# A tiled audio-tower kernel: the set-up in another order, expert gathers summed choice by choice, and 338 products with the identity in TensorE's waits

## The chip, the cores and the metric

The kernel runs on one core of a Trainium2 chip. Its time is the device time of one execution in microseconds. Before the change three runs took 1350.69, 1353.42 and 1354.23 us; the median is 1353.42 us. The profile shows another execution, which took 1348.17 us.

## The reference, cut to what matters

The input is 32 series of 750 steps with 32 features. Windows of 16 steps, taken every 8, give 92 tokens a series, and a linear map with bias makes 128 features of each. Then come two layers; each has an attention part and a feed-forward part, with a layer norm before it.

```python
h = tok(x)                      # (32, 92, 128): patches @ W.T + b
# layer 0, attention: two highway steps, then similarity attention and two gates
t = relu(x @ tW[i] + tb[i]);  c = sigmoid(x @ cW[i] + cb[i]);  x = t*c + x*(1-c)
A = relu(s1 + s2 + (x*w3) @ x.T + ab);  att = softmax(A) @ x
out = sigmoid(concat @ frW + frb) * inputs + sigmoid(concat @ ffW + ffb)**2
# layer 0, feed-forward: product keys. 8 heads, 16 best of 64 keys in either half,
# the 16 best of the pair sums, softmax, the experts that they name
q  = layernorm(x @ Wq.T + bq);  s0, s1 = l2norm(q halves) @ l2norm(keys).T
out = sum over heads and choices of w * gelu(x . down[i]) * up[i]
# positions are added; layer 1, attention: plain softmax attention with Wq, Wk, Wv
# layer 1, feed-forward: 2 shared experts, and the 4 best of 16 routed experts
```

The output is the sum of all residual parts, 32 x 92 x 128 in float32. All that is told here is in float32 unless a row says f16.

## The kernel before, in words

The 32 series form 8 groups of 4 series, 368 tokens each. The tokens of a group are cut into three sub-tiles of 128, 128 and 112. Each engine has its own program, and all programs are written from one timetable: the time line is cut into ticks, a turn is S = 496 ticks, and the tables PE_AT, ACT_AT, DVE_AT and POOL_AT (lines 91 to 125) give each step its tick within the turn. Group g does a step g turns later than group 0. The ticks set only the order of the instructions on an engine; real waiting is done by semaphores. TensorE, VectorE, ScalarE and GpSimd work through their lists in order, so an instruction that waits holds all behind it.

One group passes through some 1600 ticks, so three to four groups are in flight, and the first turns hold less work than the later ones: turn 0 has group 0 alone, up to its keys. The shared experts of group g start S*(g+2)+95, and the routed experts of a block of groups S*(last+2)+218. From there routed tiles are spread between the other steps (lists UPS and DOWNS).

Set-up runs ahead of the first tick. SyncE issues all first loads in one list (lines 476 to 525): the first group's x, the identity, 16 loads of small rows, L0_tok_W, L0_ffn_Wq, then weights. TensorE waits for all loads counted on const_in (line 581), transposes the rows into bank B0, tok_W into B1 and Wq into B2, and waits until ScalarE has copied tok_W out (lines 582 to 590). ScalarE writes cols, identW, hcols and wtokT (lines 1203 to 1209). VectorE waits for the weights, takes the key norms and centres wqcT and bqc (lines 1512 to 1526), and GpSimd scales the keys (lines 1044 to 1051).

Group 0 then goes: patch_pieces (two transposing steps with a ScalarE copy after each), patch_product (8 instructions), embedded on ScalarE, which writes hAT with a bias from cols, ln_in, token_stats on VectorE, ln on GpSimd, norm_tokens, ln_back, normed, four gated steps, scores, softmax, probs_times_values, two gates, combine, the second norm, queries, turn_queries, half_squares, key_scores, and first_keys on VectorE. A float32 product is two instructions of TensorE in the trace (the helper mm, line 575), a transpose one (the helper tr, line 579).

The routed experts of a block write their results to ys_dram. For each group 12 gathers on GpSimd (fetch, lines 1131 to 1141) bring back 3 sub-tiles times 4 choices, all counted on one semaphore g_in; add_routed on VectorE (lines 1796 to 1810) waits for all 12 and then makes 12 multiply-adds, choice by choice. gbuf holds one group, so the first gather of the next group waits for the sums of this one. Bank DN[1] is used in the set-up and, from turn 3 on, for transposed routed tokens (turn_x).

Of the kernel before, what the change touches and what calls it, by code (L numbers as in the profile page):

```python
# [24 lines left out]
NSUB = len(SUBS)  # L25
# [64 lines left out]
ADD_LAG = 12  # L90
PE_AT = dict(
# [104 lines left out]
for _bl in range(NBLK):  # L196
# [21 lines left out]
def build(nc, a, out):  # L218
    ctx = ExitStack()
    with ctx:  # L220
# [3 lines left out]
        def sem(name):  # L224
# [151 lines left out]
                                                   sem("peer_in"))  # L376
        setup_v, setup_p, setup_pe, setup_a, v_set = (sem("setup_v"), sem("setup_p"), sem("setup_pe"),
# [6 lines left out]
                              sem("g_in"))  # L384
# [76 lines left out]
        def _(sp):  # L461
# [15 lines left out]
            const(ident[:, :], a["c_ident"])  # L477
# [12 lines left out]
            const(act_raw[:, 0:4, :], a["L0_tok_W"].rearrange("d (j k) -> d j k", k=128))  # L490
# [58 lines left out]
            def keep_tiles(x):  # L549
# [4 lines left out]
                if t == 0 and bl >= 2:  # L554
                    sp.wait_ge(g_in, 16 * XDMAS * (BLOCKS[bl - 2][-1] + 1))
# [17 lines left out]
        def _(pe):  # L573
# [7 lines left out]
            pe.wait_ge(const_in, N_CONST[0])  # L581
            tr(B0[:, 0:NROWS], rows[:, :]).then_inc(setup_pe, 1)
# [349 lines left out]
            for tick in range(FIRST, TICKS):  # L932
# [94 lines left out]
        def _(pool):  # L1027
# [17 lines left out]
            pool.wait_ge(setup_v, 1)  # L1045
            pool.tensor_tensor(kn[:, :], kn[:, :], nhalf[0:PK, 0:2], ALU.pow).then_inc(setup_p, 1)
            pool.wait_ge(setup_p, 2)
            for i in range(2):
                ins = pool.tensor_tensor(keys2[:, 2 * i:2 * i + 2, :], keys[:, 2 * i:2 * i + 2, :],
                                         spread(kn, PK, 2, HALF), ALU.mult)  # L1050
            ins.then_inc(setup_p, 1)
# [79 lines left out]
            def fetch(g, i):  # L1131

                (s, k), bl = divmod(i, TOPK), BLOCK_OF[g]
                n = SUBS[s][1]
                if i == 0:
                    for r in range(2):
# [4 lines left out]
                                        bass.IndirectOffsetOnAxis(slot[0:n, bl % 2, u, k:k + 1], 0)).then_inc(g_in, 16)  # L1141
# [25 lines left out]
            for tick in range(FIRST, TICKS):  # L1167
# [5 lines left out]
                for i in range(2):  # L1173
                    if (g := at(f"ln_a{i}")) is not None:
                        ln(A, g, i)
                    if (g := at(f"ln_b{i}")) is not None:
# [25 lines left out]
        def _(ae):  # L1202
            ae.wait_ge(setup_pe, 1)
            ae.copy(cols[:, :], B0[:, 0:NROWS])
            ae.mul(identW[:, :], ident[:, :], WSCALE)
            ae.mul(hcols[:, :], B0[:, 0:NROWS], 0.5).then_inc(setup_a, 1)
            ae.wait_ge(setup_pe, 2)
            ae.copy(wtokT[:, :, :].rearrange("p j d -> p (j d)"), B1[:, :]).then_inc(setup_a, 1)
            ae.wait_ge(setup_a, 2)
# [205 lines left out]
            for tick in range(FIRST, TICKS):  # L1415
# [8 lines left out]
                if (g := at("embedded")) is not None:  # L1424
                    embedded(g)
# [78 lines left out]
        def _(dve):  # L1504
            chain = [0]

            def set_link(ins):
# [5 lines left out]
            dve.wait_ge(wts_in, N_WTS[0])  # L1513
            set_link(dve.tensor_tensor(sq[0:PK, 0:2 * HALF], keys[:, 0:2, :].rearrange("p c k -> p (c k)"),
                                       keys[:, 0:2, :].rearrange("p c k -> p (c k)"), ALU.mult))
            set_link(dve.tensor_reduce(kn[:, :], sq[0:PK, 0:2 * HALF].rearrange("p (c k) -> p c k", k=HALF), AX, ALU.add))
            dve.tensor_scalar(kn[:, :], kn[:, :], 1e-24, None, ALU.max).then_inc(setup_v, 1)
# [442 lines left out]
```

## Time and profile before

| | |
|---|---|
| three timed runs | 1350.69, 1353.42, 1354.23 us |
| the profiled execution | 1348.17 us, span 1346.3 us |
| TensorE busy (PE) | 1101.7 us, 82% |
| VectorE busy (DVE) | 924.7 us, 69% |
| ScalarE busy (ACT) | 657.1 us, 49% |
| GpSimd busy (POOL) | 737.2 us, 55% |
| mean granted TensorE clock | 0.855 |

How to read it: times are microseconds from the span's start. PE is TensorE's products, PEld its weight loads, SPq SyncE's queue of transfer issues. In a row of the timeline the first number is the start, the second the time that the instruction or the run of equal instructions took; "x8" is how many there were, and the bracket is how long the engine stood idle ahead of it and which engine's work ended that. PEclk is the granted clock of TensorE as a share of 2.4 GHz; it has two levels, 1.00 and 0.50 (1.2 GHz), so a mean of 0.75 is half the time at either.

### The profile page before, as it was taken

The page shows a single profiled execution, that of the slowest core. Times are in us where ns is not written, and L with a number is a line of the kernel's source. Part 1 is how long each engine was busy: PE and PEld are TensorE (multiplying, and loading weights), DVE is VectorE, ACT ScalarE, POOL GpSimd, SP SyncE. Part 2 cuts the span into 40 slices and gives each one's busy share as a digit, 9 for nine tenths or more (in the row PEclk, how much of TensorE's full clock was granted, in tenths as well). Part 3 has the DMA queues.
Part 4 walks back from the last instruction along what each step waited for, and adds up shares of the span by engine and source line. Part 5 has one row for each costly group of instructions (what it writes and reads, how often), then busy time and mean ns, then how long its engine had stood idle before and what let it go on. Part 6 is the DMA issues. An engine that isn't in the chain of part 4 may idle for free.

```text
span 1346.3 us, 24865 instructions
## 1 busy us (share of the span) xinstructions
PE 1101.7 (82%) x7523; PEld 864.1 (64%) x7523; DVE 924.7 (69%) x5871; ACT 657.1 (49%) x1656; POOL 737.2 (55%) x927
## 2 busy tenths in 40 slices
PE   3567678787788898899887988898978998997992
PEld 2334454565456777677666766777766787986882
DVE  1139986997798778977898599858993699613011
ACT  1233214442534467456644466656544674674561
POOL 1026134511567367146778773347787887666753
PEclk8566559685968898989898989998988999997996
DMA  4600000000002334143314543144146564765792
GB/s 104 184 0 10 3 1 1 12 1 1 1 11 83 110 105 137 41 126 109 92 58 120 152 126 96 57 138 114 57 133 186 162 192 154 239 207 152 246 301 75
DMA packets 96654, 137.91 MB, mean 102 GB/s; under 512 B 9285, under 2 KB 71176, under 8 KB 96520
## 3 DMA queue, kind: packets, MB, share of 16 engines
q0 software_dynamic: 30336, 100.85, 24.3%
q1 hardware_dynamic: 66184, 35.47, 9.4%
q8 instruction: 60, 0.98, 0.3%
q14 instruction: 74, 0.61, 0.2%
HBM read 112.76 MB, written 23.53 MB: 101 GB/s over the span
## 4 chain that ended last, share of the span: by engine, by line
DVE 35%; PE 29%; POOL 19%; issue 7%; ACT 6%; DMA 3%; SPq 0%; POOLq 0%; DVEq 0%; ACTq 0%
PE bank L575 26%; POOL gbuf L1140 5%; DVE idx L1625 4%; POOL wbuf L1164 3%; PE bank L579 3%; POOL xs_dram L1154 3%; DVE idx L1607 3%; DVE sc L1613 3%; DVE hot L1675 3%; DVE cand L1637 2%; DVE top L1619 2%; DVE hot L1682 1%; DMA wbuf<-in_c_experts_dram,wrow 1%; DVE best L1634 1%; DVE cand L1646 1%
## 5 line engine op out<-in xcount | busy, mean ns | idle before, releaser
L1401 ACT ACTIVATE hid<-bank,wbuf 128x128 f32<-128x128 f32 x672 | 192.8, 380 | 73.2 <-PE bank L575 72.8
L575 PE MATMUL bank<-xTs,wbuf 128*128 128x128 f32 x1344 | 197.3, 294 | 8.6 <-DMA wbuf<-in_c_experts_dram,wrow 8.0
L1164 POOL DMA_INDIRECT wbuf<-in_c_experts_dram,wrow x168 | 170.8, 1017 | 59.8 <-issue 33.8
L575 PE MATMUL bank<-wbuf,hid 128*128 128x128 f32 x1344 | 188.6, 286 | 6.7 <-ACT ybuf L1413 5.1
L575 PEld LDWEIGHTS bank<-xTs,wbuf 128*128 128x128 f32 x1344 | 179.0, 206 | 23.0 <-issue 13.9
L575 PEld LDWEIGHTS bank<-wbuf,hid 128*128 128x128 f32 x1344 | 173.0, 201 | 12.9 <-ACT hid L1401 6.3
L1154 POOL DMA_INDIRECT xs_dram<-xtok,slot x96 | 101.7, 1059 | 35.6 <-issue 27.1
L1140 POOL DMA_INDIRECT gbuf<-ys_dram,slot x96 | 94.1, 980 | 46.7 <-issue 39.2
L1804 DVE SCALAR_TENSOR_TENSOR otile<-gbuf,wk,otile 128x128 f32<-128x128 f32 (+1 forms) x96 | 33.2, 400 | 102.6 <-DMA gbuf<-ys_dram,slot 101.8
L1547 DVE BATCH_NORM_STATS2 bn<-bank 128x6 f32<-128x128 f32 (+1 forms) x96 | 22.2, 286 | 103.7 <-PE bank L579 103.3
L1129 POOL TENSOR_TENSOR cw_<-cw_,zr 128x432 f32<-128x432 f32 (+1 forms) x24 | 24.8, 1034 | 97.9 <-DVE zr L1657 97.7
L1625 DVE FIND_INDEX8 idx<-top,sc 128x8 uint16<-128x64 f32 (+1 forms) x384 | 75.1, 217 | 0.0
L1607 DVE FIND_INDEX8 idx<-top,sc 128x8 uint16<-128x64 f32 (+1 forms) x384 | 75.1, 217 | 0.0
L1613 DVE MATCH_REPLACE8 sc<-top,sc 128x64 f32<-128x64 f32 (+1 forms) x384 | 74.9, 209 | 0.0
L575 PEld LDWEIGHTS bank<-hot 96*128 96x128 f16 x1472 | 57.3, 110 | 23.5 <-DVE hot L1682 22.3
L1102 POOL TENSOR_TENSOR inv<-inv,nhalf 128x16 f32<-128x16 f32 (+1 forms) x24 | 70.4, 2934 | 2.0
L575 PE MATMUL bank<-hot 96*128 96x64 f16 x1472 | 59.2, 210 | 13.3 <-DVE hot L1682 13.1
L575 PE MATMUL bank<-keysBD,qnT 128*128 128x256 f32 (+1 forms) x192 | 64.1, 465 | 4.1 <-ACT nrm L1321 2.7
L1675 DVE TENSOR_SCALAR hot<-pi 96x256 f16<-96x256 int16 (+1 forms) x384 | 66.1, 252 | 0.0
L575 PE MATMUL bank<-hnT,dnT 128*128 128x368 f32 x128 | 58.7, 544 | 4.4 <-ACT act L1300 4.4
L1078 POOL TENSOR_TENSOR early<-early,arec 92x368 f32<-92x368 f32 x8 | 6.4, 797 | 101.3 <-DVE arec L1577 101.2
L1085 POOL TENSOR_TENSOR act<-act,blockmask 128x1472 f32<-128x1472 f32 x16 | 52.7, 3296 | 16.5 <-ACT act L1300 16.5
(266 smaller groups left out, 2679.0 us busy)
## 6 DMA issues: line engine op xcount, KB each, us to landing
xbuf<-xs_dram SPq DMA_DIRECT2D x39, 256.0 KB, 4.6
ys_dram<-ybuf SPq DMA_DIRECT2D x39, 256.0 KB, 2.8
xs_dram<-gbuf SPq DMA_DIRECT2D x2, 2432.0 KB, 16.2
xin<-in_x_dram SPq DMA_DIRECT2D x8, 372.0 KB
wbuf<-in_c_experts_dram,wrow POOLq DMA_INDIRECT x168, 5.1
xs_dram<-xtok,slot POOLq DMA_INDIRECT x96
gbuf<-ys_dram,slot POOLq DMA_INDIRECT x96
w<-in_L_ffn_se_w_dram SPq DMA_DIRECT2D x2, 512.0 KB
```

The source lines that it names most:

```text
L575: return pe.matmul(o, lhsT, rhs, start=start, stop=stop)
L579: return pe.transpose(o, src, ident[0:n, 0:n])
L1085: pool.tensor_tensor(v, v, blockmask[:, :].unsqueeze(1).broadcast_to([128, (q1 - q0) * N // 8, 8]), ALU.mult).then_inc(act_masked, 1)
L1102: pool.tensor_tensor(inv[0:n, k % 2, :], inv[0:n, k % 2, :], nhalf[0:n, :], ALU.pow).then_inc(n_inv, 1)
L1140: pool.indirect_dma_start(gbuf[0:n, s, k, :], None, ys_dram[bl % 2], bass.IndirectOffsetOnAxis(slot[0:n, bl % 2, u, k:k + 1], 0)).then_inc ...
L1154: pool.indirect_dma_start(xs_dram[bl % 2], bass.IndirectOffsetOnAxis(slot[0:n, bl % 2, u, k:k + 1], 0), xtok[0:n, g % 2, s, :], None).then ...
L1164: pool.indirect_dma_start(wbuf[:, r % RING, :], None, a["c_experts"], bass.IndirectOffsetOnAxis(wrow[:, bl % 2, t:t + 1], 0)).then_inc(w_i ...
L1401: ins = ae.activation(hid[:, k % 3, f, :], UP[k % 2][:, 128 * f:128 * f + 128], ACT.Gelu, bias=bias)
L1607: ins = dve.max_index(idx[0:n, r, c, 0:8], top[0:n, r, c, 0:8], sc[0:n, r, c, :])
L1613: ins = dve.match_replace(sc[0:n, r, c, :], top[0:n, r, c, 0:8], sc[0:n, r, c, :], TAKEN)
L1625: ins = dve.max_index(idx[0:n, r, c, 8:16], top[0:n, r, c, 8:16], sc[0:n, r, c, :])
L1675: dve.tensor_scalar(ph[:, 0:n // 4, p, :], pi[:, 0:w].rearrange("p (g t) -> p g t", t=8), float(p), None, ALU.is_equal)
```

## The change

Four edits.

1. First loads. The identity and L0_tok_W are issued second and third and have a semaphore of their own, first_in; the 16 loads of rows come after them.
2. Set-up order. TensorE first transposes tok_W; the transposes of the rows and of Wq (setup_rows) stand behind the first patch product. ScalarE copies only wtokT ahead of the first tick; cols, hcols and identW (setup_cols) stand just ahead of the first embedded. VectorE's set-up (setup_first) stands behind the first token_stats, and GpSimd's scaling of the keys (setup_keys) behind the first ln.
3. Gathers. A group's 12 gathers are issued choice by choice instead of sub-tile by sub-tile, with a semaphore for each choice; add_routed waits for a choice just ahead of its three multiply-adds. Three other waits on g_in become four waits each (keep_tiles, places) with the same meaning.
4. Fills. The table FILL names 72 places in TensorE's list, up to tick 1602, and how many products of the identity with itself (128x128, written to DN[1] and never read) stand there: 126 in turn 0 (92 of them ahead of the first queries), 103 in turn 1 and 109 from tick 992 on. Each stands just ahead of a step that waits for another engine.

```diff
+FILL = [(26, 19), (28, 2), (32, 2), (79, 15), (113, 2), (114, 2), (120, 8), (129, 2), (153, 8), (164, 2), (173, 3), (210, 12), (213, 2), (226, 2), (229, 2), (259, 9), (362, 3), (378, 2), (384, 8), (400, 2), (424, 3), (483, 5), (486, 2), (487, 9), (504, 2), (522, 1), (524, 2), (528, 2), (536, 2), (558, 4), (609, 2), (610, 2), (613, 14), (625, 2), (639, 3), (660, 2), (669, 3), (706, 17), (709, 2), (722, 2), (724, 1), (751, 10), (755, 1), (776, 9), (828, 6), (880, 3), (968, 5), (979, 2), (983, 4), (1000, 13), (1024, 2), (1032, 2), (1054, 4), (1071, 3), (1106, 2), (1107, 2), (1202, 8), (1205, 2), (1218, 2), (1220, 5), (1247, 10), (1272, 9), (1324, 6), (1376, 3), (1464, 6), (1475, 2), (1479, 4), (1496, 13), (1520, 2), (1540, 5), (1546, 2), (1602, 2)]
...
+FILL_AT = {t: i for i, (t, n) in enumerate(FILL)}
...
             load_x(0)
-            const(ident[:, :], a["c_ident"])
+            sp.dma_start(ident[:, :], a["c_ident"]).then_inc(first_in, 16)
+            sp.dma_start(act_raw[:, 0:4, :], a["L0_tok_W"].rearrange("d (j k) -> d j k", k=128)).then_inc(first_in, 16)
...
-            const(act_raw[:, 0:4, :], a["L0_tok_W"].rearrange("d (j k) -> d j k", k=128))
...
-            pe.wait_ge(const_in, N_CONST[0])
-            tr(B0[:, 0:NROWS], rows[:, :]).then_inc(setup_pe, 1)
+            pe.wait_ge(first_in, 32)
             for j in range(4):
                 ins = tr(B1[:, 128 * j:128 * j + 128], act_raw[:, j, :])
             ins.then_inc(setup_pe, 1)
-            for j in range(4):
-                ins = tr(B2[:, 128 * j:128 * j + 128], act_raw[:, 4 + j, :])
-            ins.then_inc(setup_pe, 1)
-
-            pe.wait_ge(setup_a, 2)
+
+            pe.wait_ge(setup_a, 1)
+
+            def setup_rows():
+
+                pe.wait_ge(const_in, N_CONST[0])
+                tr(B0[:, 0:NROWS], rows[:, :]).then_inc(setup_pe, 1)
+                for j in range(4):
+                    ins = tr(B2[:, 128 * j:128 * j + 128], act_raw[:, 4 + j, :])
+                ins.then_inc(setup_pe, 1)
...
                 if (g := at("product")) is not None:
                     patch_product(g)
+                    if g == 0:
+                        setup_rows()
...
+                if (i := FILL_AT.get(tick)) is not None:
+                    for _ in range(FILL[i][1]):
+                        mm(DN[1][:, 0:128], ident[:, :], ident[:, :])
...
-                (s, k), bl = divmod(i, TOPK), BLOCK_OF[g]
+                (k, s), bl = divmod(i, NSUB), BLOCK_OF[g]
...
-                                        bass.IndirectOffsetOnAxis(slot[0:n, bl % 2, u, k:k + 1], 0)).then_inc(g_in, 16)
+                                        bass.IndirectOffsetOnAxis(slot[0:n, bl % 2, u, k:k + 1], 0)).then_inc(g_in[k], 16)
...
             ae.wait_ge(setup_pe, 1)
-            ae.copy(cols[:, :], B0[:, 0:NROWS])
-            ae.mul(identW[:, :], ident[:, :], WSCALE)
-            ae.mul(hcols[:, :], B0[:, 0:NROWS], 0.5).then_inc(setup_a, 1)
-            ae.wait_ge(setup_pe, 2)
             ae.copy(wtokT[:, :, :].rearrange("p j d -> p (j d)"), B1[:, :]).then_inc(setup_a, 1)
-            ae.wait_ge(setup_a, 2)
+
+            def setup_cols():
+                ae.wait_ge(setup_pe, 2)
+                ae.copy(cols[:, :], B0[:, 0:NROWS])
+                ae.mul(hcols[:, :], B0[:, 0:NROWS], 0.5)
+                ae.mul(identW[:, :], ident[:, :], WSCALE).then_inc(setup_a, 1)
+                ae.wait_ge(setup_a, 2)
...
                 if (g := at("embedded")) is not None:
+                    if g == 0:
+                        setup_cols()
                     embedded(g)
...
-                dve.wait_ge(g_in, 16 * XDMAS * (g + 1))
                 dve.wait_ge(wk_done, bl + 1)
                 for k in range(TOPK):
+                    dve.wait_ge(g_in[k], 16 * NSUB * (g + 1))
...
                         token_stats(A, g, i)
+                        if g == 0 and i == 0:
+                            setup_first()
```

setup_first on VectorE and setup_keys on GpSimd hold the same instructions as lines 1513 to 1526 and 1045 to 1051 did.

## Rows read from the trace of the kernel before

**Rows 1.** The page, part 2: VectorE busy and clock, in tenths, 40 slices.

```profile
DVE  1139986997798778977898599858993699613011
...
PEclk8566559685968898989898989998988999997996
```

**Rows 2.** The windows: length, busy us (instructions) of each engine, clock, DMA share, GB/s.

```profile
24.50:66.90 42.40, 23.46 (x57) 11.82 (x58) 6.29 (x13) 9.55 (x24) 2.27 (x5) 0.50 0.58 163
70.90:76.50 5.60, 4.95 (x7) 1.50 (x7) 0.00 (x0) 0.50 (x2) 0.00 (x0) 0.50 0.00 0
90.60:214.40 123.80, 89.65 (x431) 56.29 (x431) 100.73 (x669) 34.36 (x72) 43.13 (x60) 0.64 0.01 4
214.40:344.50 130.10, 102.55 (x564) 69.97 (x564) 107.84 (x712) 51.16 (x109) 44.30 (x68) 0.76 0.01 4
```

**Rows 3.** The timeline, start of the kernel.

```profile
7.25 0.35 SPq L470 DMA_DIRECT2D act<-in_L_tok_W_dram  x1
...
12.89 1.97 PE L579 MATMUL bank<-ident,act 128*128 128x128 f32 x8
...
13.07 0.31 ACT L1205 ACTIVATE identW<-ident 128x128 f32<-128x128 f32 x1
...
14.04 0.59 ACT L1208 COPY wtokT<-bank 128x512 f32<-128x512 f32 x1 [0.58 <-PE bank L579]
...
14.68 0.88 PE L579 MATMUL bank<-ident,xin 93*128 93x93 f32 x4
...
17.62 4.43 PE L575 MATMUL bank<-early,wtokT 128*128 128x368 f32 x8 [0.56 <-ACT early L1227]
...
22.09 0.57 ACT L1232 ACTIVATE hAT<-bank,cols 128x368 f32<-128x368 f32 x1 [4.52 <-PE bank L575]
...
22.71 0.55 PE L579 MATMUL bank<-ident,hAT 128*128 128x128 f32 x3 [0.66 <-ACT hAT L1232]
```

**Rows 4.** The windows, 5 to 6 us.

```profile
5.00:6.00 1.00, 0.00 (x0) 0.00 (x0) 0.00 (x0) 0.00 (x0) 0.00 (x0) 1.00 0.20 63
```

**Rows 5.** The timeline, TensorE in turn 0 at the half clock.

```profile
27.38 0.88 PE L579 MATMUL bank<-ident,early 128*128 128x128 f32 x3 [4.12 <-ACT early L1240]
...
28.90 1.57 PE L575 MATMUL bank<-early,tw 128*128 128x368 f32 x2 [0.65 <-ACT early L1250]
...
67.98 1.97 PE L579 MATMUL bank<-ident,act 128*128 128x128 f32 x8
...
72.42 2.07 PE L575 MATMUL bank<-wqcT,hnT 128*128 128x512 f32 x2 [0.56 <-ACT hnT L1250]
```

**Rows 6.** The timeline, TensorE at the full clock, later.

```profile
214.43 1.13 PE L575 MATMUL bank<-wqcT,hnT 128*128 128x512 f32 x2 [0.35 <-ACT sc L1329]
...
267.68 0.78 PE L575 MATMUL bank<-early,tw 128*128 128x368 f32 x2
...
585.46 1.06 PE L575 MATMUL bank<-wbuf,hid 128*128 128x128 f32 x8
```

**Rows 7.** The timeline, TensorE idle ahead of a step (bracket).

```profile
35.11 1.59 PE L575 MATMUL bank<-early,tw 128*128 128x368 f32 x2 [2.38 <-DVE early L1560]
...
53.37 0.82 PE L579 MATMUL bank<-ident,early 92*92 92x92 f32 x4 [3.76 <-POOL early L1078]
...
80.63 1.11 PE L579 MATMUL bank<-ident,qc 128*128 128x128 f32 x4 [4.14 <-DVE qc L1594]
```

**Rows 8.** The windows, and the chain of waits (start, us), 195 to 215 us.

```profile
195.00:215.00 20.00, 18.30 (x104) 11.78 (x103) 4.71 (x11) 4.37 (x8) 5.03 (x4) 0.74 0.00 1
...
202.62 7.96 PE bank L575 x26
```

**Rows 9.** The timeline, gathers and their sums.

```profile
1209.62 0.95 POOL L1140 DMA_INDIRECT gbuf<-ys_dram,slot  x1 [4.40 <-DVE otile L1804]
...
1337.77 0.93 POOL L1140 DMA_INDIRECT gbuf<-ys_dram,slot  x1 [0.31 <-issue]
1340.20 3.61 DVE L1804 SCALAR_TENSOR_TENSOR otile<-gbuf,wk,otile 128x128 f32<-128x128 f32 x12 [43.44 <-DMA gbuf<-ys_dram,slot]
```

More of the change, by code:

```diff
@@ L383, in build @@
         x_ld, ys_out, g_in = ([sem(f"x_ld{i}") for i in range(2)], [sem(f"ys_out{i}") for i in range(2)],
-                              sem("g_in"))
+                              [sem(f"g_in{i}") for i in range(TOPK)])
         rt_mask, rt_count, rt_tiles, rt_rank, rt_slots, rt_pick, rt_rows = (
@@ L554, in keep_tiles @@
                 if t == 0 and bl >= 2:
-                    sp.wait_ge(g_in, 16 * XDMAS * (BLOCKS[bl - 2][-1] + 1))
+                    for landed in g_in:
+                        sp.wait_ge(landed, 16 * NSUB * (BLOCKS[bl - 2][-1] + 1))
                 sp.wait_ge(dn_out, b + 1)
@@ L1044, in _, with setup_keys @@
             pool.wait_ge(setup_p, 1)
[L1045 to L1051, printed above, removed]
+            def setup_keys():
+                pool.wait_ge(setup_v, 1)
+                pool.tensor_tensor(kn[:, :], kn[:, :], nhalf[0:PK, 0:2], ALU.pow).then_inc(setup_p, 1)
+                pool.wait_ge(setup_p, 2)
+                for i in range(2):
+                    ins = pool.tensor_tensor(keys2[:, 2 * i:2 * i + 2, :], keys[:, 2 * i:2 * i + 2, :],
+                                             spread(kn, PK, 2, HALF), ALU.mult)
+                ins.then_inc(setup_p, 1)
             links = [0]
@@ L1175, in _ @@
                         ln(A, g, i)
+                        if g == 0 and i == 0:
+                            setup_keys()
                     if (g := at(f"ln_b{i}")) is not None:
@@ L1512, in _, with setup_first @@
             dve.wait_ge(setup_p, 1)
[L1513 to L1517, printed above, removed]
[L1519 to L1526 removed]
+            def setup_first():
+                dve.wait_ge(wts_in, N_WTS[0])
+                set_link(dve.tensor_tensor(sq[0:PK, 0:2 * HALF], keys[:, 0:2, :].rearrange("p c k -> p (c k)"),
+                                           keys[:, 0:2, :].rearrange("p c k -> p (c k)"), ALU.mult))
+                set_link(dve.tensor_reduce(kn[:, :], sq[0:PK, 0:2 * HALF].rearrange("p (c k) -> p c k", k=HALF), AX, ALU.add))
+                dve.tensor_scalar(kn[:, :], kn[:, :], 1e-24, None, ALU.max).then_inc(setup_v, 1)
+                dve.wait_ge(setup_pe, 3)
+                set_link(dve.tensor_copy(wqcT[:, :], B2[:, :]))
+                for t in (wqcT, bqc):
+                    set_link(dve.tensor_reduce(bqm[:, :], heads(t, 128), AX, ALU.add))
+                    set_link(dve.tensor_scalar(bqm[:, :], bqm[:, :], 1.0 / QD, None, ALU.mult))
+                    set_link(dve.tensor_tensor(heads(t, 128), heads(t, 128), spread(bqm, 128, H, QD), ALU.subtract))
+                dve.sem_inc(setup_v, 1)
+                dve.tensor_scalar(merge16[:, :, :], merge[:, :, :], 1.0 / WSCALE, None, ALU.mult)
             links = [0]
@@ L1758, in places @@
                 if bl > 1:
-                    dve.wait_ge(g_in, 16 * XDMAS * (BLOCKS[bl - 2][-1] + 1))
+                    for landed in g_in:
+                        dve.wait_ge(landed, 16 * NSUB * (BLOCKS[bl - 2][-1] + 1))
                 dve.tensor_copy(tend[:, :], B0[0:E, 4:8])
@@ L1823, in _ @@
                         token_stats(A, g, i)
+                        if g == 0 and i == 0:
+                            setup_first()
                     if (g := at(f"gated{i}")) is not None:
```

9 lines of the change are left out of this document (1 added, 8 removed).

## The prediction

> **What bounds the kernel now.** First the slices of the page [rows 1]. From the fourth slice on VectorE is mostly at 7 to 9 tenths; in slices 2 and 3 it is at 1. The clock of TensorE is 5 to 6 tenths in slices 2 to 6, that is at 1.2 GHz most of the time, and 8 to 9 tenths later. So the kernel has a head in which a single group runs alone and each engine waits for the one before it, a part of some three turns where VectorE is near its limit and TensorE often slow, and a long rest with more routed work. The windows by turn give sizes [rows 2]. From 24.5 to 90.6 us no two engines work on different things to speak of: what counts is the length of the chain. In the turn from 90.6 to 214.4 VectorE is busy 100.7 of 123.8 us, in the next 107.8 of 130.1. VectorE therefore leaves 23 and 22 us a turn that a faster TensorE can at most win, and most of these lie in one place: from 195 to 215 us VectorE is busy 4.7 of 20 us and TensorE 18.3, at a mean clock of 0.74 [rows 8].
>
> **Term 1, the start.** Before, TensorE begins at 12.7 us when the last constant is in, and its first patch step at 14.68; hAT is complete at 22.09 + 0.57 = 22.66 [rows 3]. After, it needs the identity and tok_W alone. They are issued right behind x, but x is narrow: in the window from 5 to 6 us only 0.20 of the 16 DMA engines' time is used, at 63 GB/s [rows 4], so three engines carry x, and its 372 KB take 5.9 us, to about 8.5 us. What of the identity and tok_W falls to these three engines (3/16 of 320 KB, 60 KB at 63 GB/s, 1 us) stands behind x if each engine keeps its order. I take 9.8 us; the other end is 7 us (not held by x: issued some 4.5 us earlier than its 7.25, and from there to its use were 5.6 us, with other loads in between [rows 3]). The Trainium skill, DMA: Bandwidth & Descriptors, "Why a DMA increments its semaphore by 16 and not by 1", says that such a transfer is spread over the largest number up to 16 that divides the slowest dimension of both sides; for 93 rows that is three, and by it the later end holds; the share of 0.20 agrees.
>
> Then four transposes, half of the eight that took 1.97 [rows 3], 1.0 us; ScalarE's copy 0.6; so at 11.5 us the 19 fills begin. At this point x is in: nothing hides these fills, they stand on the path. A fill is two instructions of 128 columns. Eight transposes of one such instruction each took 1.97 us at the half clock, 0.22 apiece after the first [rows 5], so 0.44 us a fill; at the full clock eight instructions of 128 columns took 1.06, 0.11 apiece after the first [rows 6], so 0.22. All slow would be 8.4 us, all fast 4.2. The clock rises somewhere in between: before, the first product's eight instructions, 4.43 us without a pause, were still slow, and the three transposes behind them, at 22.71, took 0.55 us against 0.88 for the three at 27.38 [rows 3, 5]. So I take two thirds of the fills as slow: 6.5 us, end at 18.0. From there the way to hAT took 22.66 - 14.68 = 7.98 us, of it 0.88 x 2 + 4.43 = 6.2 on TensorE. At the full clock TensorE's part is 0.55 of it (the ratio is worked out below), 3.4, so 5.2 us; and the rows' transpose and the three small steps of ScalarE (identW's took 0.31 [rows 3], I put 0.25 for each of the four) now lie between the product and embedded, 1.0 us. That makes hAT at 24.2, against 22.7: +1.5 us. Ends: data at 7 us, -1.3; all fills slow and the rest slow too, 11.5 + 8.4 + 8.0 + 1.0 = 28.9, +6.2. What is late next if the fills were not there would be x itself, at about 8.5 to 9.5.
>
> The first slices of the page print the clock as full although TensorE had done nothing; yet the eight transposes at 12.89 took the same 1.97 us as those at 67.98, which lie in a window of 0.50 [rows 3, 5, 2]. So the durations decide, and the kernel starts slow. The Trainium skill, TensorE: Matmul & The Clock Gate, "What's actually happening", says the same of the default state, at 1.2 GHz. By the printed clock the fills would cost 4.2 us and hAT be there at 21.9, which would make this term -0.8.
>
> VectorE's set-up is moved behind the first statistics: some 5 us of work, now in a stretch in which VectorE is busy 6.3 of 42.4 us and GpSimd 2.3 [rows 2], so it and GpSimd's keys are hidden. TensorE's transposes of Wq (1 us) run while ScalarE makes cols. Each costs nothing; uncovered they would be 5, 1 and 1 us. The constants, in before 12.89 [rows 3], are in time for setup_rows at 21 us.
>
> **Term 2, the chain of turn 0.** From 24.5 to 66.9 and from 70.9 to 76.5 us TensorE is busy 23.5 + 4.95 = 28.4 us, all at a clock of 0.50 [rows 2], and every one of these steps is waited for. The same steps at the full clock: the highway pair 1.57 against 0.78, the query pair 2.07 against 1.13 [rows 5, 6]; with the fixed part at the end of each that is a ratio of 0.50 to 0.55, and I take 0.55. Fully fast saves 12.8 us. Will it be fast? The fills ahead of the waits nearly close them: 15 ahead of ln_back, 3.3 us in a gap of 4.12 [rows 5]; 8 twice, 1.8 in gaps of 2.38; 12, 2.6 in 3.76 [rows 7]; pairs, 0.44 in 0.65. They end before the step that they precede may start, so they cost nothing at the full clock. Behind the queries there is no fill, and TensorE waits 4.14 us there [rows 7], more than in any filled place: I expect the clock to fall there, so nothing is counted from turn_queries to the first key scores. For lapses elsewhere I take off a tenth: -11.5. Ends: 0 and -15.2 (also the rest to 90.6 us).
>
> **Term 3, turns 1 to 3.** In the place from 195 to 215 us [rows 8] the chain runs on TensorE: queries 4.1 us and the later part of the layer norm 0.9 at the half clock, turn_queries 1.1, and the first of 7.96 us of expert products. At the full clock the queries lose 1.9, the norm 0.35, the transposes 0.4, and four to six expert products at 0.3 each 1.5: -4.2 each in turns 1 and 2 (from 325 to 345 us the clock and busy times are the same, 0.75 and 18.3). Turn 3 has it fast already. Outside this place VectorE has some 6 us of idle time a turn; a quarter of it, -1.5 each, and -1 in turn 3, whose fills end early. Overfull waits are hidden by VectorE there. Sum -12.4; ends 0 (VectorE hides it all) and -25.
>
> **Term 4, gathers.** The last gather starts at 1337.77, all twelve sums 1340.20 to 1343.81, 3.61 us [rows 9]. After, nine of them lie beside the last gathers and three are left: -2.7. In the middle GpSimd waits 4.40 us for the sums of a group before it may gather the next [rows 9]; that is 2.7 shorter each time, but weights and TensorE stand elsewhere: -1. Ends -2.0 and -8. The stores follow as before.
>
> **Sum.** +1.5 - 11.5 - 12.4 - 3.7 = -26.1. Against the profiled execution (span 1346.3, time 1348.2) that is 1322; this execution is 5.3 us below the median of the three timed runs. The difference applied to the median 1353.4 gives 1327, my forecast. The later turns begin relative to the earlier ones, and no transfer in them is tied to the clock on the wall, so a gain in the head is kept.
>
> **The rivals.**
> - *Warm, but VectorE hides it.* Term 3 is 0 to -2, the rest stands: 1339. For it: VectorE is at 9 tenths in many slices [rows 1]. Against: the place of rows 8, where it is idle three quarters.
> - *Warm everywhere.* The fills hold the clock over the 4.14 us too and the start costs nothing: -1 - 15 - 21 - 4 = -41, 1312. For it: few waits are left unfilled. Against: the unfilled one is the longest.
> - *The fills cost more than they bring; slower.* If the clock rises too late or falls in each wait, each fill is 0.44 us and the batches overrun: 15 by 2.5, 8 twice by 1.1, 12 by 1.5, 9 by 1.6, the pairs and threes by 2 in all, 9.9 us in turn 0, and the start +6.2; gathers -3.7: +12, 1366. It decides when less than a third of the filled stretch is at the full clock. Against: filled TensorE works without a pause of a microsecond, and steadily busy stretches in the trace are followed by the full clock.
> - *The fills do nothing to the clock and take no place either* (the clock does not count them): as the last, in part, 1350 to 1366.
>
> **How the numbers follow.** Forecast 0.58 (own range 1318 to 1337), VectorE hides it 0.19, warm everywhere 0.15, slower 0.05, no effect 0.03. The range from 1310 to 1345 holds 0.85 of it, with the bounds of the start and of term 3. A difference of 0.3%, 4 us, is about what a measurement of this kernel can tell from none. Faster by more: 0.92; within: 0.03; slower: 0.05.
>
> **What would show it.** Right: the clock tenths of slices 2 to 6 at 8 or 9, and half again just behind the first queries; hAT at about 24 us; first_keys of group 0 at 80 instead of 90.6, of group 1 near 200; the last sums in a group of three of 0.9 us. Wrong: 19 fills over by 16 us (start too dear), windows of 0.50 between 25 and 65 us (no clock), or turn 1 still 123 us from first_keys to first_keys (VectorE hides it), and a longer turn from turn 3 on, which nothing here forecasts.

## The result, and the profile after

The changed kernel took 1321.1 us (median of four runs, 1319.75 to 1322.86), the kernel before in the runs beside it 1352.1 us. The ratio is 0.9773 with a 95% interval from 0.9748 to 0.9798, so 31 us were saved where 26 were forecast. The profiled execution took 1320.7 us, its span is 1318.9; against the profiled execution of the kernel before, 1348.2 us, that is 27.4 us less.

The page, part 2, of the kernel after: the busy tenths of VectorE and the clock tenths in 40 slices.

```profile
DVE  1259969995999499949998599858894599623001
...
PEclk9979989898987999999799989998988989998997
```

Against [rows 1] the clock is up from the first slice that counts; the 7 in the third slice, from 66 to 99 us, holds most of the one lapse of turn 0. The windows of the kernel after, with the columns of [rows 2]:

```profile
26.30:60.00 33.70, 29.23 (x195) 23.33 (x194) 11.63 (x29) 9.54 (x24) 3.75 (x9) 1.00 0.69 199
60.00:82.20 22.20, 13.23 (x40) 7.85 (x38) 2.21 (x7) 6.50 (x15) 6.37 (x8) 0.62 0.00 0
82.20:199.50 117.30, 95.13 (x673) 73.41 (x673) 100.99 (x673) 34.91 (x73) 43.15 (x60) 0.93 0.02 5
199.50:329.00 129.50, 112.57 (x736) 85.15 (x734) 108.91 (x721) 52.11 (x111) 45.13 (x71) 0.88 0.01 4
```

The first window is turn 0 from just behind the first statistics to ahead of the second layer norm: the clock is 1.00 where it was 0.50. TensorE is busier than before only because the fills count as work. The second window is the queries and key scores of group 0, at 0.62. The third window runs from the first keys of group 0 to those of group 1: 117.3 us, where the kernel before took from 90.6 to 215.1, 124.5 us with VectorE busy for 101.4. VectorE is as busy as it was, 101 us, so its idle part shrank from 23 to 16.

The start, from the timeline of the kernel after (start, length, as in [rows 3]):

```profile
9.94 1.11 PE L585 MATMUL bank<-ident,act 128*128 128x128 f32 x4 [9.94 <-DMA act<-in_L_tok_W_dram]
...
11.73 6.71 PE L581 MATMUL bank<-ident 128*128 128x128 f32 x38 [0.67 <-ACT wtokT L1222]
...
18.27 0.49 PE L585 MATMUL bank<-ident,xin 93*128 93x93 f32 x4
...
20.42 2.74 PE L581 MATMUL bank<-early,wtokT 128*128 128x368 f32 x8
...
23.86 0.57 ACT L1252 ACTIVATE hAT<-bank,cols 128x368 f32<-128x368 f32 x1
...
24.86 3.51 PE L581 MATMUL bank<-ident 128*128 128x128 f32 x30
...
29.31 0.54 PE L585 MATMUL bank<-ident,early 128*128 128x128 f32 x3 [0.93 <-ACT early L1260]
...
30.49 0.86 PE L581 MATMUL bank<-early,tw 128*128 128x368 f32 x2 [0.19 <-ACT early L1270]
```

The four transposes begin at 9.94 us; the 38 instructions of the 19 fills take 6.71 us; the first patch step starts at 18.27; the product takes 2.74 instead of 4.43 us; hAT is complete at 24.43. Behind it 30 instructions of fills end at 28.4 and ln_back starts at 29.31, so that wait is covered and not overrun. The highway pair is at 0.86 instead of 1.57 us [rows 5].

How far each stage is ahead of the kernel before, by the start of the same VectorE instruction (the sum of squares, of sub-tile 0 of each group), in us. For groups 0 to 7 they start in the kernel before at 77.2, 198.0, 328.6, 463.2, 597.4, 736.8, 879.3 and 1028.9:

| kernel | g0 | g1 | g2 | g3 | g4 | g5 | g6 | g7 | last sum ends |
|---|---|---|---|---|---|---|---|---|---|
| after | -8.8 | -14.2 | -17.0 | -19.7 | -19.7 | -18.9 | -18.6 | -19.0 | 1316.4 (before 1343.8), -27.4 |

Three quarters of the lead is there when group 3 begins, it is then kept over 600 us of full turns, and 8 us more come between group 7 and the end. These are readings of one execution of each kernel. Up to hAT the runs below with the same start differ from this one by up to 1.4 us, so a lead is good to some 2 us.

### The profile page after: what moved, and what is told of

Read it like the earlier page. It is cut to its first block, busy times and chain, and to the rows that moved or that the text cites. A ratio compares the mean times of both kernels' runs of the same rounds, so it can differ in the third digit from the quotient of the medians.

```text
span 1318.9 us, 26246 instructions
## 1 busy us (share of the span) xinstructions
PE 1121.2 (85%) x8199; PEld 912.3 (69%) x8199; DVE 925.1 (70%) x5871; ACT 656.2 (50%) x1656; POOL 736.4 (56%) x927
## 3 DMA queue, kind: packets, MB, share of 16 engines
q8 instruction: 65, 1.06, 0.3%
## 4 chain that ended last, share of the span: by engine, by line
DVE 43%; PE 27%; POOL 13%; issue 7%; ACT 5%; DMA 3%; SPq 0%; POOLq 0%; DVEq 0%; ACTq 0%
PE bank L581 25%; DVE idx L1648 4%; POOL gbuf L1156 4%; DVE hot L1698 4%; DVE sc L1636 4%; DVE idx L1630 4%; POOL wbuf L1180 3%; DVE cand L1660 2%; PE bank L585 2%; DVE top L1642 2%; DMA wbuf<-in_c_experts_dram,wrow 2%; DVE hot L1705 2%; POOL xs_dram L1170 2%; DVE cand L1669 2%; DVE hot L1702 2%
## 5 line engine op out<-in xcount | busy, mean ns | idle before, releaser
L581 PEld LDWEIGHTS bank<-ident 128*128 128x128 f32 x676 | 92.3, 209 | 10.6 <-issue 4.0
L581 PE MATMUL bank<-ident 128*128 128x128 f32 x676 | 96.9, 294 | 0.7 <-ACT wtokT L1222 0.7
L1698 DVE TENSOR_SCALAR hot<-pi 96x256 f16<-96x256 int16 (+1 forms) x384 | 66.2, 251 | 0.0
L581 PEld LDWEIGHTS bank<-hot 96*128 96x128 f16 x1472 | 50.5, 103 | 22.6 <-DVE hot L1705 21.2
L581 PE MATMUL bank<-hot 96*128 96x64 f16 x1472 | 52.6, 201 | 15.4 <-DVE hot L1705 15.1
L581 PE MATMUL bank<-keysBD,qnT 128*128 128x256 f32 (+1 forms) x192 | 60.5, 445 | 4.7 <-ACT nrm L1341 2.4
## 6 DMA issues: line engine op xcount, KB each, us to landing
xs_dram<-gbuf SPq DMA_DIRECT2D x2, 2432.0 KB, 15.8
```

The lines of the kernel that those rows point to most:

```text
L581: return pe.matmul(o, lhsT, rhs, start=start, stop=stop)
L1698: dve.tensor_scalar(ph[:, 0:n // 4, p, :], pi[:, 0:w].rearrange("p (g t) -> p g t", t=8), float(p), None, ALU.is_equal)
```

## The experiments

Each run has the kernel before beside it on the same chip, and the ratio is to that. The changed kernel has 0.9773. The chips differ: the kernel before took 1352.1 us beside the changed kernel, 1348.8 beside e1 to e4, 1350.6 beside e5 to e8 and 1353.7 beside e9 to e11. A difference of medians between two rows can therefore be up to 5 us off what the ratios give, and where the two disagree both are told.

| run | what it is | median us | ratio, 95% interval |
|---|---|---|---|
| e1 | changed, no fills | 1341.0 | 0.9930 (0.9909 to 0.9951) |
| e2 | changed, old gathers | 1327.6 | 0.9838 (0.9791 to 0.9886) |
| e3 | changed, without the 19 first fills | 1317.9 | 0.9766 (0.9702 to 0.9829) |
| e4 | changed, old set-up | 1323.0 | 0.9814 (0.9764 to 0.9864) |
| e5 | changed, fills in turn 0 alone | 1335.2 | 0.9883 (0.9857 to 0.9909) |
| e6 | changed, the wait behind the queries filled | 1319.4 | 0.9766 (0.9737 to 0.9794) |
| e7 | early products instead of the 19 | 1316.8 | 0.9734 (0.9699 to 0.9768) |
| e8 | e6 and e7 together | 1312.1 | 0.9706 (0.9678 to 0.9733) |
| e9 | changed, fills of turns 1 to 3 doubled | 1324.6 | 0.9785 (0.9757 to 0.9812) |
| e10 | before, fills alone | 1326.9 | 0.9815 (0.9790 to 0.9840) |
| e11 | e8 with 28 early products | 1311.0 | 0.9689 (0.9673 to 0.9705) |

### Taking the parts out one at a time

**No fills.**

```diff
-FILL = [(26, 19), (28, 2), ...]
+FILL = []
```

> The changed kernel with an empty fill table (set-up order and gathers stay). My theory (the fills raise TensorE's clock, and the 19 first ones stand on the path): the first patch step starts at 11.7 us instead of 18.3, hAT is complete at about 20.7 instead of 24.4 us (-3.7), the clock is 0.50 from 25 to 85 us, the chain of turn 0 is some 10 us longer and turns 1 to 3 some 11 us: 1338 to 1340 us. Rival 1 (the gain is the new set-up order and the gathers, the clock in the head does not matter): 1317 to 1322. Rival 2 (the late turns also depend on the fills): above 1345.

Measured 1341.0 us, ratio 0.9930: of the 2.27% that the whole change brings, 1.6% goes with the fills. The timeline of this run:

```profile
12.84 0.88 PE L585 MATMUL bank<-ident,xin 93*128 93x93 f32 x4 [0.68 <-ACT wtokT L1222]
...
15.72 5.27 PE L581 MATMUL bank<-early,wtokT 128*128 128x368 f32 x8 [0.56 <-ACT early L1247]
...
21.76 0.57 ACT L1252 ACTIVATE hAT<-bank,cols 128x368 f32<-128x368 f32 x1
```

The first patch step starts at 12.84, 5.4 us earlier than with the fills, and hAT is complete at 22.33, 2.1 us earlier and not 3.7 as expected: the slow clock eats the rest (the eight instructions of the product, all at the half clock, took 5.27 us, against 2.74), and tok_W came 1.1 us later in this run, at 11.05. The first keys of group 0 come at 90.0 us, as before. The rival that the new order alone brings the gain is out.

**Fills alone.** The kernel before with the fill table and the lines that read it, nothing else of the change.

```diff
+                if (i := FILL_AT.get(tick)) is not None:
+                    for _ in range(FILL[i][1]):
+                        mm(DN[1][:, 0:128], ident[:, :], ident[:, :])
```

> The kernel before with the fill table alone; old set-up, old gathers. If the three parts add up (fills some 20 us by the run without them, gathers 6, set-up 2): 1329 to 1330. If the gathers' 6 us need the other parts or the fills bring less alone: 1333 or more.

1326.9 us, 0.9815: the fills alone bring 1.85%, some 2 us more than expected. With 0.7% for the two other parts alone (e1) that is 2.55% against the 2.27% of all; the parts add up within the intervals.

**Old gathers.**

```diff
-                (k, s), bl = divmod(i, NSUB), BLOCK_OF[g]
+                (s, k), bl = divmod(i, TOPK), BLOCK_OF[g]
...
+                dve.wait_ge(g_in, 16 * XDMAS * (g + 1))
...
                 for k in range(TOPK):
-                    dve.wait_ge(g_in[k], 16 * NSUB * (g + 1))
```

> The changed kernel with the gathers of before (sub-tile by sub-tile, one semaphore, all 12 waited for). My theory after seeing the changed trace: 2.5 us at the end (nine of twelve sums beside the last gathers) and some 4 us between the gathers of groups 5 and 6, where GpSimd waits for the sums of group 5: 1327 to 1328, with the first gather of group 6 nearly 10 us after the last of group 5, as before (5.8 in the changed kernel). Rival 1 (the term as predicted, 2.7 + 1): 1325. Rival 2 (the 4 us are an accident of the clock and the order of the weights): only 2.5 us, 1323.5.

1327.6 us against 1321.1, 6.5 us by the medians and 8.8 by the ratios: the prediction had 3.7 for this part. The intervals overlap by a little (0.9791 to 0.9886 against 0.9748 to 0.9798). There is a second pair that differs in the gathers alone: the fills alone (e10, old gathers) and the run with the old set-up below (e4, new gathers). It gives 3.9 us by the medians and nothing by the ratios, 0.9815 against 0.9814. So the times leave the size of this part open between 0 and 9 us, and the traces are the better witness. The place in the middle, first in this run and then in the kernel after (GpSimd's last gather of group 5, VectorE's sums, GpSimd's first gather of group 6):

```profile
1179.27 0.94 POOL L1155 DMA_INDIRECT gbuf<-ys_dram,slot  x1 [0.30 <-issue]
...
1183.60 3.61 DVE L1826 SCALAR_TENSOR_TENSOR otile<-gbuf,wk,otile 128x128 f32<-128x128 f32 x12 [5.55 <-DMA gbuf<-ys_dram,slot]
...
1188.00 0.95 POOL L1155 DMA_INDIRECT gbuf<-ys_dram,slot  x1 [3.24 <-DVE otile L1826]
```

```profile
1178.69 1.05 POOL L1156 DMA_INDIRECT gbuf<-ys_dram,slot  x1 [0.30 <-issue]
...
1182.71 0.90 DVE L1828 SCALAR_TENSOR_TENSOR otile<-gbuf,wk,otile 128x128 f32<-128x128 f32 x3 [1.39 <-DMA gbuf<-ys_dram,slot]
...
1184.52 0.94 POOL L1156 DMA_INDIRECT gbuf<-ys_dram,slot  x1 [0.30 <-issue]
```

With the old gathers the last one is issued at 1179.27, the twelve sums start at 1183.60, and the next group's first gather at 1188.00, 8.7 us later. With the new ones only three sums are left at 1182.71 and the next gather is issued at 1184.52, 5.8 us behind 1178.69. That is 2.9 us in the place where the prediction put 1. The last block's first gather of the kernel after is 25 us ahead of the kernel before, where groups 6 and 7 began 19 us ahead; with the old gathers it is 21.6 ahead, where they began 20.6 and 20.4 ahead. At the end, in the kernel after:

```profile
1304.21 0.88 DVE L1828 SCALAR_TENSOR_TENSOR otile<-gbuf,wk,otile 128x128 f32<-128x128 f32 x3 [36.52 <-DMA gbuf<-ys_dram,slot]
...
1308.01 0.88 DVE L1828 SCALAR_TENSOR_TENSOR otile<-gbuf,wk,otile 128x128 f32<-128x128 f32 x3 [2.93 <-DMA gbuf<-ys_dram,slot]
...
1311.68 0.88 DVE L1828 SCALAR_TENSOR_TENSOR otile<-gbuf,wk,otile 128x128 f32<-128x128 f32 x3 [2.80 <-DMA gbuf<-ys_dram,slot]
1312.87 0.93 POOL L1156 DMA_INDIRECT gbuf<-ys_dram,slot  x1 [0.30 <-issue]
1315.52 0.88 DVE L1828 SCALAR_TENSOR_TENSOR otile<-gbuf,wk,otile 128x128 f32<-128x128 f32 x3 [2.96 <-DMA gbuf<-ys_dram,slot]
```

Nine sums run beside the gathers, three follow the last. From the last gather's start (1312.87) to the end of the last sum (1316.40) there are 3.5 us, before 6.0 (1337.77 to 1343.81) [rows 9]: 2.5 us. So 5.4 us are seen in two places. All other traces agree: with the old gathers the two stretches took 8.3 to 9.8 and 6.0 to 6.2 us (three kernels), with the new ones 5.8 to 7.0 and 3.4 to 3.6 (ten kernels). In the second pair, e10 and e4, it is 2.3 and 2.7 us less. Some 5 us is what the traces show.

**Old set-up.** The fills and the new gathers stay, the first transfers and the order of the set-up are those before.

```diff
-            pe.wait_ge(first_in, 32)
+            pe.wait_ge(const_in, N_CONST[0])
+            tr(B0[:, 0:NROWS], rows[:, :]).then_inc(setup_pe, 1)
```

> The kernel before with the fills and the new gathers, but the first transfers and the set-up in the old sequence. My theory: the constants are in at 12.7, the first patch step starts behind the 19 fills at about 21 us, the new order saves the path 2.9 us of waiting for constants and costs it 1 us behind the product: 1323 to 1324. Rival (set-up order is worth nothing, or VectorE's set-up ahead of the statistics blocks now that TensorE is faster): 1321 or 1327 and more.

1323.0 us, ratio 0.9814 against 0.9773: the new order is worth 1.9 us by the medians and 5.5 by the ratios, but the intervals (0.9764 to 0.9864 here) overlap, and the pair e2 and e10, which differs in the set-up alone, gives the opposite sign by the ratios (0.9838 with the new order, 0.9815 with the old). By time it is not shown. In the head of the trace it is: the first patch step starts at 20.78 and hAT is complete at 26.33 us, 1.9 us later than after the change; in the five kernels with the new order and all 19 first fills hAT is complete at 24.43 to 25.80, in the two with the old order and these fills at 26.33 and 28.49. It does not last: group 3 begins 20.9 us ahead of the kernel before with the old order (e4) and 19.7 with the new. That the new order shortens the whole kernel is not shown.

### What the first 19 fills cost and buy

```diff
-FILL = [(26, 19), (28, 2), ...]
+FILL = [(28, 2), ...]
```

> The changed kernel without the 19 fills at tick 26; all other 319 stay. My theory: they stand on the path for 6.5 us and buy the clock early; without them the first patch step starts at 11.7 us, its work runs at the half clock until about 18 us, hAT is complete at 20 to 21 us instead of 24.4, and the following fills raise and hold the clock: 1317 to 1318. Rival (without the 19 the clock rises only after the steps of turn 0 have run slow, because each wait is only part filled at the half clock and the batches overrun): 1322 to 1332, with a clock of 0.50 in most of 25 to 60 us.

```profile
12.10 0.88 PE L585 MATMUL bank<-ident,xin 93*128 93x93 f32 x4 [0.68 <-ACT wtokT L1222]
...
15.22 2.77 PE L581 MATMUL bank<-early,wtokT 128*128 128x368 f32 x8
...
18.70 0.57 ACT L1252 ACTIVATE hAT<-bank,cols 128x368 f32<-128x368 f32 x1
```

Without them the patch step starts at 12.10 and is slow, but the clock was up by the product (2.77 us), and hAT is complete at 19.27, 5.2 us earlier than with them; the clock of the window from 25 to 60 us is 1.00 here too. The first keys come at 76.4 instead of 82.2 us in the profiled execution. In time the four runs lie from 1309.4 to 1322.9, median 1317.9, 0.9766: the 19 are not needed in the runs seen, and the time is not told apart from the changed kernel's (3.2 us less by the medians, 0.9 by the ratios). What the spread of 13 us comes from, one profiled execution cannot say.

**Products ahead of the data.** TensorE multiplies a tile of zeros while it waits for tok_W, and the 19 are gone.

```diff
+WARM = 20
...
+            pe.wait_ge(setup_p, 1)
+            for _ in range(WARM):
+                mm(DN[1][:, 0:128], keysBD[:, 0:128], keysBD[:, 128:256])
             pe.wait_ge(first_in, 32)
```

> The 19 fills at tick 26 are taken away; instead TensorE makes 20 products of a zeroed tile (keysBD, ready at 2.3 us) while it waits for tok_W. All other fills stay. My theory (the 19 stand on the path because they begin only when the data is in): the 20 end before 10 us, the clock is up by then, the first patch step starts at 11.5 us instead of 18.3 and hAT is complete at 17.5 to 18 instead of 24.4: 1314 to 1315. Rival 1 (work ahead of the data does not raise the clock, or zeros do not): hAT at 19.5, as without the 19 fills, 1317. Rival 2 (next constants or weights are late then): hAT early, but the first highway step not before 24 us.

The timeline, and then three windows of the same run:

```profile
2.36 7.46 PE L582 MATMUL bank<-keysBD 128*128 128x128 f32 x40 [2.36 <-POOL t L1061]
...
10.10 0.66 PE L586 MATMUL bank<-ident,act 128*128 128x128 f32 x4 [0.28 <-DMA act<-in_L_tok_W_dram]
```

```profile
8.00:38.00 30.00, 25.46 (x165) 19.63 (x163) 8.69 (x23) 8.27 (x18) 2.77 (x7) 1.00 0.55 149
38.00:42.00 4.00, 4.00 (x22) 3.75 (x21) 1.41 (x4) 1.16 (x8) 0.39 (x1) 0.61 1.15 348
...
56.00:76.00 20.00, 12.88 (x30) 7.66 (x31) 2.17 (x6) 5.17 (x12) 5.02 (x4) 0.50 0.02 6
```

The 40 instructions lie from 2.36 to 9.82 us, in the wait; tok_W's transposes start at 10.10 already fast (0.66 against 1.11 us), and hAT is complete at 17.64, 6.8 us earlier than in the changed kernel. Zeros raise the clock as well. Yet the first keys come at 76.7, only 5.5 us earlier, and the time is 1316.8 instead of 1314: the clock fell for a while at 39 us and again from 56 to 76 us (0.50), where the changed kernel still had it up until 64 us. Part of the lead was lost again to the clock.

### The wait behind the queries

```diff
-FILL = [..., (259, 9), (362, 3), ...]
+FILL = [..., (259, 9), (332, 15), (339, 5), (362, 3), ...]
...
-                        mm(DN[1][:, 0:128], ident[:, :], ident[:, :])
+                        mm((UP if tick < 345 and tick > 300 else DN)[1][:, 0:128], ident[:, :], ident[:, :])
```

> The changed kernel with 20 more fills (15 at tick 332 and 5 at tick 339, written to UP[1]) in the one long wait of turn 0 that has none, behind the queries of group 0, where the changed trace shows the clock falling at 64.4 us for 17 us. My theory: the clock stays up there, turn_queries, half_squares and the key scores are 2.3 us shorter and first_keys of group 0 comes at about 80 instead of 82.2; kept to the end: 1319. Rival (the clock falls all the same, as half_squares gives it little to do): 1321 to 1322, first_keys at 82 or later.

In the changed kernel the queries of group 0 and what follows them read so:

```profile
62.75 0.53 PE L585 MATMUL bank<-ident,early 128*128 128x128 f32 x3 [2.39 <-ACT early L1260]
...
63.84 1.80 PE L581 MATMUL bank<-wqcT,hnT 128*128 128x512 f32 x2 [0.55 <-ACT hnT L1270]
...
65.57 2.07 PE L581 MATMUL bank<-bqc,ones 1*128 1x512 f32 x2
...
71.78 1.12 PE L585 MATMUL bank<-ident,qc 128*128 128x128 f32 x4 [4.14 <-DVE qc L1617]
```

The first query product was slow in part (1.80 us) and the second in full (2.07 us, as in [rows 5]), TensorE waited 4.14 us, and the transposes behind it took 1.12 us. So the clock was down, but it had fallen at 64.2 us, ahead of that wait and not in it. What stood before the fall is the layer norm ahead of the queries: from 60 to 64 us TensorE was busy 1.06 of 4 us, with a wait of 2.39 us ahead of ln_back (the first line) that has no fill either; the table has none behind tick 259 and ahead of tick 362. With the 20 fills the window there is

```profile
60.00:80.00 20.00, 16.23 (x82) 12.10 (x82) 2.43 (x9) 6.20 (x14) 6.55 (x8) 0.83 0.00 1
```

0.83 where the changed kernel had 0.60 from 60 to 80 us, and the first keys come at 80.27 instead of 82.15 us. The clock did not stay up, as was expected: it fell at 65.0 us, again behind a stretch with little work (busy 1.16 of 4 us from 61 to 65), but it was back at 71.8 instead of 81.2 us. A run with fills ahead of ln_back was not made. The time is 1319.4, ratio 0.9766: 1.9 us in the trace, too little to be told from 0.9773 in time.

Both together:

> Both: 20 products of a zeroed tile while TensorE waits for tok_W in place of the 19 fills, and the 20 more fills behind the queries of group 0. If the two gains add up: 1312 to 1313. If the rivals of both hold: 1317 and more.

1312.1 us, ratio 0.9706 (0.9678 to 0.9733), clear of the changed kernel's interval: 9 us, where e7 alone gave 5 and e6 alone 1 by the ratios. In that run TensorE waited 2.03 us behind the 20 early products for tok_W, and the clock fell at 13 us. So the last run has 28:

> As the run with early products and filled gap, with 28 early products instead of 20: there TensorE waited 2.03 us behind the last of them for tok_W and the clock fell for 3.4 us at 13.1 us. If 28 close that wait, the clock stays up, hAT is complete at 18 instead of 19.6: 1310 to 1312. Rival (28 at the half clock take 12 us in a run in which the clock rises late, and delay the first transposes): 1312 to 1315.

```profile
2.37 9.30 PE L582 MATMUL bank<-keysBD 128*128 128x128 f32 x56 [2.37 <-POOL t L1061]
...
11.50 0.60 PE L586 MATMUL bank<-ident,act 128*128 128x128 f32 x4
...
18.41 0.57 ACT L1256 ACTIVATE hAT<-bank,cols 128x368 f32<-128x368 f32 x1
```

1311.0 us, ratio 0.9689 (0.9673 to 0.9705), the lowest of all, though the interval meets that of e8, and the steadiest (1309.9 to 1311.6). The 56 instructions end at 11.67, and TensorE does not wait behind them; whether they held the transposes up, the rows do not say. hAT is complete at 18.98, against 19.61 in e8, where 18 was expected.

### The turns after turn 0

```diff
-FILL = [..., (487, 9), (504, 2), ...]
+FILL = [..., (487, 9)]
```

> The changed kernel with only the 126 fills of turn 0 (ticks below 496). My theory: the queries of group 0 come as early as in the changed kernel (68 us, 9 earlier than before), and the 11 us that turns 1 to 3 gave are lost, most of them between the queries of group 0 and group 1 (7 us there in the changed kernel), since these turns run half slow again: 1331 to 1332 (1321 + 10 to 11). Rival (VectorE sets the pace of turns 1 to 3 and they were shorter only because turn 0 ended earlier): 1321 to 1324.

1335.2 us, 0.9883, 14 us more than the changed kernel and 3 more than expected. Its windows:

```profile
80.00:200.00 120.00, 89.17 (x484) 59.93 (x483) 100.30 (x667) 33.40 (x70) 40.68 (x59) 0.70 0.01 4
200.00:330.00 130.00, 103.87 (x566) 71.17 (x565) 107.83 (x710) 51.21 (x109) 44.27 (x68) 0.75 0.01 4
```

The clock is 0.70 and 0.75 there. Group 0's squares come 8.0 us ahead of the kernel before, group 1's 9.4, group 2's 9.7, group 3's 11.0: the lead of turn 0 is kept, and of the 10.9 us of turns 1 to 3 only 3.0 are left. (The profiled execution, 1328.7 us, was the fastest of the five, and is 8 us longer than that of the changed kernel.) The rival "VectorE hides it" is out.

Is an overfull wait free in these turns?

```diff
-FILL = [..., (504, 2), (522, 1), ...]
+FILL = [..., (504, 4), (522, 2), ...]
```

> The changed kernel with the 212 fills from tick 496 on doubled to 424; turn 0 as it is. The prediction costed overfull waits in turns 1 to 3 at nothing, hidden by VectorE. By that: 1321 to 1324. Rival (the waits are some three quarters filled already, so 0.22 us of most of the 212 added fills stands on TensorE ahead of a step that is due, and TensorE's steps are waited for at the end of each turn): at 10 to 25 us more, 1331 to 1346.

```profile
80.00:200.00 120.00, 107.41 (x846) 89.25 (x845) 100.24 (x667) 33.50 (x70) 40.74 (x59) 0.95 0.02 5
200.00:330.00 130.00, 120.55 (x918) 96.31 (x917) 108.49 (x712) 52.77 (x114) 47.54 (x70) 0.99 0.01 4
```

1324.6 us, 0.9785. The clock is 0.95 and 0.99, higher than in the changed kernel (0.92 and 0.88 in the same windows), and still group 1 is 8.8 us ahead instead of 14.2. Group 0 was 8.0 ahead instead of 8.8, so turn 1 brought 0.8 instead of 5.4 us: 4.6 us lost with 103 added fills. Groups 2 and 3 are 14.6 and 17.2 ahead, so half comes back. "Hidden by VectorE" holds for the sum within some 2 to 4 us (ratios and medians), not for turn 1.

## Why the prediction was right, and where it was off

**Term 1, the start** (forecast +1.5, hAT at 24.2). Measured 24.43 and 22.66, +1.8. The data came at 9.94 against 9.8, the fills ended at 18.2 against 18.0, the way from there took 6.2 against 6.2. That all three hit so closely is in part luck: in the other kernels with the same loads the data came at up to 11.41 us, and in those with the 19 fills too hAT was complete at up to 25.80. One reading was off, without harm: the first product's 4.43 us before were not all at the half clock, as e1 shows with 5.27. The share of 0.20 [rows 4] was the right row: in the kernel after the share of the DMA engines is 0.66 from 3 to 5 us, 0.20 from 5.5 to 7.5 and 0.50 from 8 to 9.5, as it would be if a part of the identity and tok_W stood behind x. The Trainium skill's rule for how many engines share a transfer (DMA: Bandwidth & Descriptors, "Why a DMA increments its semaphore by 16 and not by 1") names three engines for x, and the 0.20 and the 9.94 us agree with it. That the kernel starts slow, whatever the clock printed for the first slices, is shown by the transposes: 1.11 us at 9.94 in the changed kernel, 0.66 behind early products. The Trainium skill, TensorE: Matmul & The Clock Gate, "What's actually happening", and the trace agree on that. The early end of the range (fills of no use, data at 7 us) never showed.

**Term 2, turn 0** (forecast -11.5). From hAT to the first keys it took 68.0 us before and 57.7 after: -10.3. The steps were right but for one: the prediction let the clock fall in the unfilled 4.14 us behind the queries, and it fell at 64.2 us, within the first query product, behind the unfilled layer norm ahead of them, which the prediction did not count among the open waits. The two query products took 1.80 and 2.07 us instead of 1.13 each, which is the missing 1 us.

**Term 3, turns 1 to 3** (forecast -12.4). From the squares of group 0 to those of group 3 the lead grew by 10.9 us in the changed kernel, and by 9.6 to 15.8 in the eight other kernels with the same fills there; taking out these fills cost 14 us in the medians. The sum was right, its distribution was not: forecast 5.7, 5.7 and 1, seen 5.4, 2.8 and 2.7. The step that was off is that the queries' 1.9 us count whole. The chain of waits of the kernel after, 306 to 323 us (start, length), and behind it two rows of the chain of the kernel before in the same place:

```profile
306.49 2.03 DVE hot L1698 x16
308.52 1.03 DVE hot L1702 x8
...
309.57 2.10 DVE hot L1705 x2
...
311.71 4.58 PE bank L581 x68
...
317.01 6.37 PE bank L581 x26
```

```profile
323.81 4.09 PE bank L575 x4
...
333.13 7.56 PE bank L575 x26
```

Before, the queries (4.09 us at the half clock) stand in the chain. After, they were done at 310.9, but ahead of the expert products stand the sums of the sub-tile before, and these wait for VectorE's hot (5.2 us, three rows of the chain), which ends at 311.67. VectorE has taken TensorE's place in the chain here, so only the part of it behind 311.7 is worth a faster clock. This does not explain the distribution: the same rows of hot stand in the chain of turn 1 (178.21 to 183.39 us), where the lead grew by 5.4, and in turn 2 of the fills alone (307.08 to 312.27), where it grew by 7.0. Why turn 2 gave half of turn 1 in the changed kernel stays open. Turn 3 was under-sized: it gave 2.7 here and 3.9 to 4.9 in the eight others, where the prediction had 1 because it took the clock as full already; over 344.5 to 479 us of the kernel before it was 0.82, and 0.90 over 329 to 459.5 us after.

**Term 4, gathers** (forecast -3.7). 6.5 or 8.8 us by the run that undoes it, 3.9 or 0 by the second pair, 5.4 and 5.1 in the two places of the traces. The 2.7 at the end was 2.5. The 1 for the middle was too small: it was 2.9 at groups 5 and 6, and 2.3 in the second pair. I had the wait of 4.40 us [rows 9] in view and discounted it because weights and TensorE stand elsewhere; in the one place looked at they did not; where the rest of the 8 us between group 7 and the end comes from was not followed (with the old gathers, e2, nothing was gained there). This term is short by 1 to 2 us.

**The rivals.** The slower one needed a clock that does not rise; in the changed kernel and in e3, e4, e6, e7, e8 and e11 it was at its full level before 18 us. In e1, without fills, it was there too, at 21.5 us behind the slow product, and back at half at 24.9, where the waits of the layer norm begin: in turn 0 the fills keep the clock more than they raise it. "Warm everywhere" (1312) was no fact of this kernel. e8 and e11 took 1312.1 and 1311.0, but they do not confirm its sum: the clock still fell in both ahead of the first keys (in e11 from 59.4 to 66.2 us), and its means from 80 to 200 us were 0.90 and 0.91, against 0.92 in the changed kernel, and from 200 to 330 us 0.95 and 0.92, against 0.88.

**The sum.** In the profiled executions 27.4 us were saved, where 26.1 were forecast for them, and this closeness is in part errors that cancel: turns 0 to 3 with the start gave 19.7 (forecast 22.4), and the stretch from group 7 to the end gave 8.4, where 3.7 were forecast for all gathers; between groups 3 and 7 0.7 were lost. The rest of the way from 26 to 31 is that the profiled execution of the kernel before, 1348.2 us, lies 4 us under its median and that of the kernel after at its median. The stated range of 1318 to 1337 held the 1321.1.

## What to carry to other kernels

Where one engine's steps are waited for in turn and TensorE is at its half clock, its waits are worth filling with idle products of a size that ends before the step: 338 of them alone brought 25 us of 1352 here, though TensorE, the busiest engine, was busy for 18 us more (1119.5 against 1101.7). Start them ahead of the first data rather than behind it (0.9734 against 0.9773, with intervals that overlap a little), and look for the stretch with little work ahead of the place where the clock falls as well as behind it (here the one ahead was left open in every run). Moving a small transfer up helped little here, where a large one on few DMA engines stood in front; and a consumer that can use its transfers in parts should wait for the parts.

## What the runs showed of the hardware that I had not expected

Products of an all-zero tile raised the clock as well as real ones (behind them the four transposes took 0.66 us, against 1.11). The clock can also fall with TensorE mostly busy: in the run with early products it fell at 38.8 us, and TensorE had been busy 3.90 of the 4 us from 34 to 38, with short products of 92 columns for a good part; the same products in e6, from 43.4 to 46 us, were followed by no fall. Why is open. The first x, 372 KB in 93 rows, moved at 63 GB/s, and tok_W, issued at 2.2 to 2.7 us, was first used at 9.9 to 11.4 us in the nine kernels that moved it up and in which TensorE waited for it.
